# Sharing the adjacency row sums between VectorE and GpSimd in a four-layer graph network

### What does this kernel compute?

```python
h = relu(layernorm(x)); x = x + L0(h, adj)  # small GCN on the first 25 nodes, five groups
h = relu(layernorm(x)); x = x + L1(h, adj)  # (eps*h + adj@h) @ W1 + b1, rmsnorm, silu, @ W2 + b2
h = relu(layernorm(x)); x = x + L2(h, adj)
#   d_out = sum(adj, axis=1); d_in = sum(adj, axis=2)
#   s_out = rsqrt(d_out) or 0; s_in = rsqrt(d_in) or 0
#   L = I - s_out * adj * s_in;  softplus(xn @ W_self + (L @ xn) @ W_neigh)
h = relu(layernorm(x)); x = x + L3(h, adj)  # relu(d^-1/2 * adj * d^-1/2 @ (h @ W.T + b))
```

### What does the change do?

The helper `half(ap, g)` takes columns 0 to 511 (`g` 0) or 512 to 1023 (`g` 1). VectorE's sums keep their places in its queue and take the left half; GpSimd takes the right half, in one block between the powers of the late blocks and the power of block 0. TensorE waits for both.

```diff
+        summed_right = sem("rows_summed_right")
...
                 pe.wait_ge(summed, NB - 1)
+                pe.wait_ge(summed_right, NB - 1)
                 for k in range(NB):
                     last = mm(acc2[1][:, k:k + 1], blk(rowsum, k), ones[:, 0:1], start=True, stop=True)
...
                 if i == 0:
                     dve.wait_ge(adj_in[ORDER[0]], 16)
-                    first = raw[:, ORDER[0], :]
+                    first = half(raw[:, ORDER[0], :], 0)
                 else:
                     dve.wait_ge(summed, i)
-                    first = rowsum[:, :]
+                    first = half(rowsum, 0)
                 dve.wait_ge(adj_in[ORDER[i + 1]], 16)
-                v.tensor_tensor(rowsum[:, :], first, raw[:, ORDER[i + 1], :], ALU.add).then_inc(summed, 1)
+                v.tensor_tensor(half(rowsum, 0), first, half(raw[:, ORDER[i + 1], :], 0), ALU.add).then_inc(summed, 1)
...
                 pw(rs1[:, c], ve1[:, c], len(tiles)).then_inc(ln1_pow, 1)
+            pool.wait_ge(ln1_pow, 2)
+            for i in range(NB - 1):
+                if i == 0:
+                    pool.wait_ge(adj_in[ORDER[0]], 16)
+                    first = half(raw[:, ORDER[0], :], 1)
+                else:
+                    pool.wait_ge(summed_right, i)
+                    first = half(rowsum, 1)
+                pool.wait_ge(adj_in[ORDER[i + 1]], 16)
+                gp.tensor_tensor(half(rowsum, 1), first, half(raw[:, ORDER[i + 1], :], 1), ALU.add).then_inc(summed_right, 1)
+            pool.wait_ge(summed_right, NB - 1)
             pool.wait_ge(ln1_var, 3)
             pw(rs1[:, 0:1], ve1[:, 0:1], 1).then_inc(ln1_pow, 1)
```

### What did one profiled run look like?

One profiled execution on the slowest core, in us unless ns is written; L12 is line 12 of the kernel. 1 busy time (PEld: TensorE's weight loads), 2 busy tenths in 40 slices (PEclk: granted clock), 3 DMA queues, 4 the chain that ended last, 5 costly groups with the idle time before them and its releaser, 6 DMA issues.

```text
span 103.9 us, 1556 instructions; the slowest of 8 cores (100.6 to 103.9 us)
## 1 busy us (share of the span) xinstructions
PE 91.8 (88%) x473; PEld 70.4 (68%) x473; DVE 74.0 (71%) x255; ACT 51.6 (50%) x120; POOL 32.1 (31%) x54
## 2 busy tenths in 40 slices
PE   4999999999999987999399599999999889869950
PEld 3684569875885534679198298888889558748930
DVE  5472370717697989996999998888616969944491
ACT  3434006999000951660715857676556896570310
POOL 0052021000005000796662344422300389388000
PEclk9999955559999999999999999999999999999996
DMA  2999999999600000000000000000000000000033
GB/s 69 161 247 294 321 357 340 323 326 224 163 29 0 0 0 0 0 0 0 3 0 0 0 6 0 3 0 0 0 6 0 0 0 0 0 0 9 0 101 101
DMA packets 4384, 8.01 MB, mean 77 GB/s; under 512 B 373, under 2 KB 2678, under 8 KB 4376
## 3 DMA queue, kind: packets, MB, share of 16 engines
q1 hardware_dynamic: 4230, 7.84, 25.8%
q10 hardware_dynamic: 146, 0.07, 0.3%
HBM read 7.38 MB, written 0.52 MB: 76 GB/s over the span
## 4 chain that ended last, share of the span: by engine, by line
PE 57%; DVE 24%; issue 8%; ACT 5%; POOL 3%; DVEq 0%; ACTq 0%
PE turn L231 7%; PE acc L238 6%; PE acc L235 5%; PE acc L236 5%; PE mlp L354 5%; PE acc L245 4%; PE hid L293 4%; DVE rowsum L697 3%; PE turn L303 3%; DVE adjL L686 3%; POOL rs L1042 3%; PE acc L260 2%; DVE u L888 2%; PE acc L335 2%; PE turn L344 2%
## 5 line engine op out<-in xcount | busy, mean ns | idle before, releaser
L235 PE MATMUL acc<-adjH,v2H 128*128 128x512 f32 (+1 forms) x46 | 17.5, 380 | 2.2 <-ACT v2H L577 1.8
L238 PE MATMUL acc<-adjH,v2L 128*128 128x512 f32 (+1 forms) x46 | 16.7, 362 | 0.8 <-DVE v2L L875 0.8
L1042 POOL TENSOR_TENSOR rs<-ve,power 128x2 f32<-128x2 f32 (+3 forms) x7 | 6.5, 931 | 32.4 <-DVE ve L711 22.7
L236 PE MATMUL acc<-adjL,v2H 128*128 128x512 f32 (+1 forms) x46 | 16.2, 353 | 0.0
L532 ACT ACTIVATE h<-x,sh,rs 128x128 f32<-128x128 f32 x8 | 3.4, 483 | 17.2 <-DVE sh L718 17.2
L235 PEld LDWEIGHTS acc<-adjH,v2H 128*128 128x128 f32 x46 | 8.7, 189 | 4.1 <-ACT v2H L577 2.2
L231 PE MATMUL turn<-still 128*128 128x512 f32 x25 | 10.1, 562 | 1.5 <-DVE still L726 1.5
L238 PEld LDWEIGHTS acc<-adjH,v2L 128*128 128x128 f32 x46 | 8.6, 188 | 3.3 <-DVE v2L L875 1.2
L354 PE MATMUL mlp<-weights,sT 128*128 128x128 f32 x64 | 8.8, 281 | 1.7 <-DVE x L915 1.7
L354 PEld LDWEIGHTS mlp<-weights,sT 128*128 128x128 f32 x64 | 7.8, 191 | 3.5 <-issue 2.1
L245 PE MATMUL acc<-raw,h 128*128 128x512 f32 x20 | 10.0, 634 | 0.0
(11 more groups left out here) (187 smaller groups left out, 197.7 us busy)
## 6 DMA issues: line engine op xcount, KB each, us to landing
raw<-in_adjT SPq DMA_DIRECT2D x8, 512.0 KB, 12.6
w<-in_w SPq DMA_DIRECT2D x2, 640.0 KB, 9.7
out<-w SPq DMA_DIRECT2D x4, 128.0 KB, 1.8
weights<-in_weights SPq DMA_DIRECT2D x1, 448.0 KB, 16.5
rows<-in_rows SPq DMA_DIRECT2D x1, 320.0 KB, 13.7
x<-in_x SPq DMA_DIRECT2D x1, 256.0 KB, 10.8
w<-in_L_gnn_W SPq DMA_DIRECT2D x1, 256.0 KB
x<-in_x SPq DMA_DIRECT2D x1, 192.0 KB, 3.5
```

The lines of the kernel that those rows point to most:

```text
L235: mm(dst, sH, mH, start=start, stop=False)
L236: mm(dst, sH, mL, start=False, stop=False)
L238: return mm(dst, sL, mH, start=False, stop=stop)
L1042: return gp.tensor_tensor(dst, src, power[0:dst.shape[0], 0:n], ALU.pow)
```

### How long did it take before?

| | before |
|---|---|
| median of 3 runs | 105.5 us (105.5 to 105.68) |
| the profiled execution | 105.76 us, its span 103.9 us on the slowest core |
| spans of the eight cores | 100.6 to 103.9 us |
| PE busy | 91.8 us, 88% |
| DVE busy | 74.0 us, 71% |
| ACT busy | 51.6 us, 50% |
| POOL busy | 32.1 us, 31% |

### Did it help?

New time over old: 1.0108, so slower.

The changed kernel took 106.75 us (median of 5 runs, 106.3 to 107.45); the kernel before, run beside it, 105.58 us (105.5 to 105.88). The ratio is 1.0108 with a 95% interval of 1.0084 to 1.0131: about 1.1% slower. The profiled execution took 106.3 us with a span of 104.5 us, so its trace shows about half of the median loss.

The account below looks back on a forecast made before the run. It took the path through block 0's power to the first hidden matmul, then the row-sum matmuls, as the bound: 0.5 + 0.26 = 0.76 us, less a little for contention, gave 104.9 us, 0.6 us less than before; range 104.2 to 105.8 us.

Parts of the forecast that it names:

- GpSimd can add 512 columns in 1.3 to 1.6 us: GpSimd's half-width sums: estimated from 0.88 us for 256 columns, with 9 to 11 us for all seven.
- the seven additions end by about 28 us: GpSimd's queue: sums start near 17 us as tiles land and end four microseconds before the power of block 0 is due.
- a shorter VectorE sum frees the power of block 0 by 0.5 us: GpSimd's power beside VectorE's second sum: 1.52 us, freed 0.5 us sooner, which reaches the hidden stage.
- of the 2 us saved ahead of the row-sum matmuls 0.26 us counts: VectorE's last four sums: 2 us saved, but TensorE waited only 0.26 us for them, so only that counts.
- The sum, 0.76 us saved: Whole path: 0.5 us at the power of block 0 plus 0.26 us ahead of the row-sum matmuls.
- contention in the other direction: GpSimd's additions slowing VectorE: only a little taken off the 0.76 us saving, leaving 0.6 us.
- counter-case: GpSimd's additions hold up VectorE between 24 and 30 us or run past 32 us: 106.3 us; chance of slower 0.20.

### Why was the prediction wrong?

It forecast 104.9 us and a likely gain; the kernel became 1.1% slower (106.75 us). The path in question runs through block 0 of `h`: VectorE makes its variance, GpSimd raises that to a power, VectorE makes a shift from the power, and behind it comes the first matmul of the hidden layer. The low parts are VectorE's subtractions of the rounded from the raw adjacency tiles. Point by point:

- **That GpSimd can add 512 columns in 1.3 to 1.6 us: right.** Undisturbed, each took 1.27 us.
- **That the seven additions end by about 28 us: wrong, and the first half of the miss.** They ended between 30.0 and 33.2 us in the eight cores. Beside VectorE's operations single additions took up to 6.17 us. The power of block 0 stands behind them in GpSimd's queue; in three cores it waited 2.2 to 4.9 us for them.
- **That a shorter VectorE sum frees the power of block 0 by 0.5 us: right.** With VectorE's sums of the left halves alone, and no addition on GpSimd, that power fell from 1.52 to 0.99 us in every core.
- **That of the 2 us saved ahead of the row-sum matmuls 0.26 us counts: right in size.** With the left halves alone the way from the first hidden matmul to the row-sum matmuls was 0.32 us shorter. In the slowest core of the changed kernel this was lost again, as its row-sum matmuls ran partly at the low granted clock (2.26 instead of 1.95 us).
- **The sum, 0.76 us saved: the saving was there.** The left halves alone gave 104.66 us, ratio 0.9882 (0.9835 to 0.9930), which is 0.7 to 1.7 us.
- **That contention in the other direction costs only "a little": wrong, and the step that failed.** The trace of the kernel before had shown a small GpSimd operation growing beside a wide VectorE sum, 0.99 us where 0.19 is usual:

```profile
41.97 0.19 POOL L1065 TENSOR_TENSOR sse<-ss,rms_eps 128x1 f32<-128x1 f32 x1 [8.25 <-ACT junk L615]
...
42.90 0.99 POOL L1065 TENSOR_TENSOR sse<-ss,rms_eps 128x1 f32<-128x1 f32 x1
```

The prediction booked that as a gain from narrower sums and did not price seven wide GpSimd operations on the same footing. Put on top of VectorE's full sums, the additions gave 108.17 us, ratio 1.0223: they cost 2.2%, near twice what the halves save.
- **Its counter-case, the additions holding up VectorE between 24 and 30 us or running past 32 us, is what happened,** both parts of it, though it was given a chance of only one in five. Its 106.3 us is near the measured time by luck: two holds of 1.5 us each, less the 0.76 us saved, would be 107.7 us.

The main cause, shown: GpSimd's additions read SBUF, and beside them VectorE's operations with two SBUF inputs wait, or the additions wait for those. In the changed kernel's slowest core a pair of low parts went from 2.34 to 3.72 us, and in cores whose TensorE ran alike the variance of block 0 came 1.64 us late (mean 30.82 before, 32.46 us after). In another core an addition went from 1.27 to 6.17 us. With each addition replaced by a memset, which reads nothing, at the same place and behind the same tile, the kernel took 104.89 us, ratio 0.9940 instead of 1.0108, every memset 0.95 or 0.96 us long and the power of block 0 never more than 0.3 us behind its variance. By the Trainium skill, page "SBUF — State Buffer", section "Who interferes with whom", a VectorE instruction with two SBUF inputs contends with a GpSimd instruction that reads SBUF and not with one that only writes it. The trace and that run agree: the low parts and the shift grew, while the reduction (1.52 us beside additions) and the product from PSUM (0.67 us) did not, and no low part beside a memset was held up. One measurement does not fit a hold by every GpSimd instruction that reads SBUF: with each addition replaced by a power of six columns, VectorE's shift beside one took 0.19 us, where beside an addition it took 1.26.

The order of GpSimd's queue is a link and not a cause by itself. Behind the memsets the power was never late; behind the held-up additions it was, by 2.2 to 4.9 us in three cores. Moving it did not help. The first column below is the time from the variance of block 0 to the first hidden matmul, the second from there to the first residual sum, in us, in the eight cores of each trace.

| | variance to hidden matmul | to residual sum |
|---|---|---|
| before | 7.67 to 7.68 | 11.9 |
| left halves alone | 7.14 to 7.15 | 11.6 |
| memsets in place of the additions | 7.14 to 7.15 | 11.6 |
| changed | 7.15 in four cores, 7.4, 8.7, 8.7, 12.0 | 11.3 to 11.9 |
| power ahead of the last two additions | 8.23 to 8.43 | 11.6 in four, 12.7 to 12.8 in four |
| those two also behind the shift | 8.35 to 8.37 | 11.6 in six, 12.5, 12.7 |

With the power moved ahead of the last two additions the next addition held up the shift (0.16 to 1.15 us); with those two behind the shift as well they fell on the next low parts (0.69 to 1.75 us). Either way it cost each core 1.1 to 1.3 us of path against the left halves alone, and the kernels took 107.01 and 107.35 us. That is not all of their time, since their first hidden matmul came at 38.8 and 39.7 us on average over the cores, and the changed kernel's at 39.4. Both also lost about 1 us in some cores because the granted clock fell to 0.5 in the hidden stage, four cores of eight and two of eight. No core of the kernel before, of the changed kernel, of the left halves or of the memsets shows such a fall there, so additions on this path and a low clock behind it go together in these traces; why some cores are hit and others with the same 2 us of TensorE idle time are not stays open.

Open: the trace of the changed kernel is of its fastest run and shows 0.5 us of the 1.2 us (106.3 against 105.76 us). The rest is in executions without a trace, whose cores differ in mean granted clock (0.914 to 1.0), as those of the kernel before do in a later session (0.918 to 1.0). Whether the low clock in the hidden stage is part of it no trace can show. It is also open how the cost divides between VectorE held up and GpSimd held up.

### What carries over to other kernels?

Before elementwise work is given to an idle GpSimd, list what VectorE runs at the same time: if that has two SBUF inputs and GpSimd's work reads SBUF, one holds the other up, and whichever stands on the path waits: VectorE here for up to one addition of 1.3 us at a time, GpSimd for several VectorE operations in a row. Halving an operation between the two engines can then cost more than it saves, and moving the work along the queue, in the two ways tried here, only chose another victim. Look at TensorE's granted clock in both traces as well: here some cores lost as much at the low clock as by the hold. A wait that shrinks because one engine's operation becomes shorter is a sign of the same coupling: price it in both directions.

### What had not been expected of the hardware

- GpSimd can be kept waiting across several VectorE instructions. The addition of 6.17 us started at 20.25 us, beside a VectorE that was never idle: 0.7 us of copies from PSUM, two full low parts, 0.8 us of products from PSUM and a third low part, and ended at 26.42 us, 1.16 us after the last of them (24.06 + 1.20 = 25.26 us). It did not take its turn between them. The section "🔬 SBUF: two separate sides" of the page "SBUF — State Buffer" of the Trainium skill calls the shared port pair an exclusive lock that goes to whoever starts first; in this core the addition had started 0.74 us ahead of the first low part (20.25 against 20.99 us) and did not keep it from its usual 1.2 us. Here the measurement and that rule differ, unless the start in the profile, which is rough on GpSimd, is not the start of the hold; no run shows which.
- A GpSimd operation need not read much to be held up: a power of 128 x 6 grew from 1.32 to 2.79 us. It did not hold VectorE in turn (a shift beside it took 0.19 us), while an addition of 128 x 512 made a one-column VectorE operation wait nearly as long as itself (0.16 to 1.15 us).
- Writes from GpSimd are free of it: a memset of 128 x 1024 took 0.95 us beside VectorE's low parts at 1.2 us each.
